# A state-space recurrence recut into units of four states by 32 channels, with all drives made on TensorE

## What was changed

Each tile's 16 states are cut into 16 units: a unit holds four states of 32 channels, one state in each quarter of the partitions. A unit's drive is made on TensorE alone by 16 products (four batches, four column quarters), the four quarters with different diagonals; GpSimd and the B rows in SBUF no longer take part. GpSimd weighs 15 of the 16 units of a tile, VectorE one. Four units are added by four products, one for each column quarter, with a 128x32 matrix `add_up` that sums the four state blocks. For the decays delta must lie four times over the partitions: each tile's delta is stored to device memory and loaded back four times into `spread`. The rings are 10 weighed states, 4 drives and 3 decays; PE makes drives three units ahead. Softplus takes its relu within one VectorE instruction, and the w_out rows load early. In the diff, lines that the change removes (all of them printed above) and the declarations of semaphores are left out, marked by "...".

```diff
@@ -1221,122 +1221,105 @@
                     x_dbl()
...
+def mixer_scan(nc, wd, a_neg, dsk, ident, bc_scratch, d_scratch, w_out, rows, places, u, gate, xd):
...
     with ExitStack() as ctx:
         st = Stage(nc, ctx, "s")
...
         TILES = G * DT
...
+        Q = 4
+        UNITS = Q * Q
+        RING, DRIVES, DECAYS = 10, 4, 3
+        at = lambda name, shape, place: nc.alloc_sbuf_tensor_at(f"s_{name}", shape, F32, offset=place)
+        diag = at("diag", [P, N, BG, L], places[0])
+        c_row = at("c_row", [P, Q, T], places[1])
+        spread = at("spread", [P, 2, Q, BANK], places[1] + 16 * 1024)
+        du_t = at("du_t", [P, 2, BG, P], places[2])
+        du = at("du", [P, BANK], places[2] + 4 * 1024)
+        add_up = at("add_up", [P, P // Q], places[2] + 6 * 1024)
+        b_turned = at("b_turned", [P, B, N], places[2] + 7 * 1024)
+        delta = st.sb("delta", [P, 2, BANK])
+        decay = st.sb("decay", [P, DECAYS, BANK])
+        state = st.sb("state", [P, RING, BANK])
         ps = st.ps("ps", [P, 8, BANK])
...
+        y_ps, drive, d_ps, turn_ps = ps[:, 0:2, :], ps[:, 2:2 + DRIVES, :], ps[:, 6, :], ps[:, 7, :]
...
+        spread_in = st.sems("spread_in0", "spread_in1")
         block = ctx.enter_context(nc.Block())
         by_batch = lambda t: t.rearrange("p (b l) -> p b l", l=L)
         cols_of = lambda t: slice(t // DT * BANK, (t // DT + 1) * BANK)
...
+        block_of = lambda j: slice(32 * j, 32 * j + 32)
+        steps = [(t, r // Q, r % Q, UNITS * t + r) for t in range(TILES) for r in range(UNITS)]
+        BY_DVE = 9
+        by_dve = lambda q: q % UNITS == BY_DVE
+        dve_units = lambda q: q // UNITS + (1 if q % UNITS > BY_DVE else 0)
+        soft_no = lambda t, i: 3 * t + i + 1
+        finish_no, close_no = (lambda t: 2 * t + 1), (lambda t: 2 * t + 2)
+        MID = TILES // G
+        LEAD = 3
         @block.sync
         def _(sp):
...
+            def load_row(g):
                 cols = slice(g * BANK, (g + 1) * BANK)
...
+                for i in range(Q):
+                    sp.dma_start(c_row[block_of(i), :, cols],
+                                 bc_scratch[N:2 * N, cols].rearrange("(k i) n -> i k n", i=Q)[i].partition_broadcast(32))\
+                      .then_inc(row_in[g], 16)
+            def spread_delta(t):
+                sp.wait_ge(delta_out, t + 1)
+                sp.dma_start(d_scratch[t], delta[:, t % 2]).then_inc(d_stored, 16)
+                sp.wait_ge(d_stored, 16 * (t + 1))
+                if t >= 2:
+                    sp.wait_ge(decayed, UNITS * (t - 1))
+                for i in range(Q):
+                    sp.dma_start(spread[block_of(i), t % 2], d_scratch[t].rearrange("(j c) n -> c j n", c=32))\
+                      .then_inc(spread_in[t % 2], 16)
+            load_row(0)
+            spread_delta(0)
+            load_row(1)
+            sp.dma_start(rows[:], w_out).then_inc(w_out_in, 16)
+            for t in range(1, TILES):
+                spread_delta(t)
+            sp.wait_ge(w_out_in, 16)
         @block.gpsimd
         def _(pool):
...
+            def first_diagonal(n):
+                nc.gpsimd.tensor_tensor(diag[:, n], ident[:].unsqueeze(1).to_broadcast([P, BG, L]),
+                                        b_turned[:, 0:BG, n].unsqueeze(2).to_broadcast([P, BG, L]),
+                                        ALU.mult).then_inc(diag_pool, 1)
             def make_du(t):
                 pool.wait_ge(delta_out, t + 1)
...
+                pool.wait_ge(du_turned, t)
+                nc.gpsimd.tensor_tensor(du[:], delta[:, t % 2], u[:, t % DT, cols_of(t)], ALU.mult).then_inc(du_out, 1)
+            def weigh(t, k, q):
+                pool.wait_ge(scanned, q + 1)
+                s = state[:, q % RING]
+                nc.gpsimd.tensor_tensor(s, s, c_row[:, k, cols_of(t)], ALU.mult).then_inc(pool_weighed, 1)
+            pool.wait_ge(b_turned_out, 1)
+            for n in range(2 * Q, 3 * Q):
+                first_diagonal(n)
+            for t, k, j, q in steps:
+                if q % UNITS == 0 and t % DT == 0:
+                    pool.wait_ge(row_in[t // DT], 16 * Q)
+                if not by_dve(q):
+                    weigh(t, k, q)
+                if q % UNITS == 6 and t + 1 < TILES:
                     make_du(t + 1)
...
         @block.scalar
         def _(act):
@@ -1344,132 +1327,108 @@
             def size_delta(t):
                 act.wait_ge(d_made, t + 1)
...
+                if t >= 2:
+                    act.wait_ge(du_out, t - 1)
+                    act.wait_ge(d_stored, 16 * (t - 1))
+                nc.scalar.activation(delta[:, t % 2], d_ps, ACT.Abs).then_inc(soft_out, 1)
+                act.wait_ge(soft_out, soft_no(t, 0))
+                nc.scalar.activation(delta[:, t % 2], delta[:, t % 2], ACT.Exp, scale=-1.0).then_inc(soft_out, 1)
             def log_delta(t):
...
+                act.wait_ge(soft_out, soft_no(t, 1))
+                nc.scalar.activation(delta[:, t % 2], delta[:, t % 2], ACT.Ln, bias=1.0).then_inc(soft_out, 1)
             def empty_du(t):
                 act.wait_ge(du_turned, t + 1)
                 if t >= 2:
...
+                    act.wait_ge(driven, UNITS * (t - 1))
+                nc.scalar.copy(du_t[:, t % 2], by_batch(turn_ps)).then_inc(du_t_out, 1)
+            def make_diagonal(n, g):
                 if g:
...
+                    act.wait_ge(driven, UNITS * (MID - 1) + Q * (n // Q + 1))
                 for b in range(BG):
...
+                    nc.scalar.activation(diag[:, n, b], ident[:], ACT.Copy,
+                                         scale=b_turned[:, BG * g + b, n:n + 1]).then_inc(diag_act, 1)
+            size_delta(0)
+            log_delta(0)
+            act.wait_ge(b_turned_out, 1)
+            make_diagonal(3 * Q, 0)
+            make_diagonal(3 * Q + 1, 0)
+            empty_du(0)
+            make_diagonal(3 * Q + 2, 0)
+            make_diagonal(3 * Q + 3, 0)
             act.wait_ge(a_ready, 2)
...
+            act.wait_ge(zeroed, 2)
+            for t, k, j, q in steps:
+                r = q % UNITS
+                if r == 0:
+                    act.wait_ge(spread_in[t % 2], 16 * Q * (t // 2 + 1))
+                if q >= DECAYS:
+                    act.wait_ge(scanned, q - DECAYS + 1)
+                nc.scalar.activation(by_batch(decay[:, q % DECAYS, :])[:, :, 1:], by_batch(spread[:, t % 2, j, :])[:, :, 1:],
+                                     ACT.Exp, scale=a_neg[:, Q * (t % DT) + j, k:k + 1]).then_inc(decayed, 1)
+                if r == 1 and t + 1 < TILES:
+                    size_delta(t + 1)
+                if r == 3 and t + 1 < TILES:
                     log_delta(t + 1)
...
+                if r == 10 and t + 1 < TILES:
                     empty_du(t + 1)
...
+                late = q - UNITS * (MID - 1) - Q
+                if 0 <= late < UNITS and late % Q < 2:
+                    make_diagonal(late, 1)
         @block.vector
         def _(dve):
             dve.memset(xd[XD:P, :], 0.0).then_inc(zeroed, 1)
...
+            dve.memset(by_batch(decay[:].rearrange("p r n -> p (r n)"))[:, :, 0:1], 0.0).then_inc(zeroed, 1)
+            dve.tensor_reduce(add_up[:], ident[:].rearrange("p (i c) -> p c i", i=Q), AX.X, ALU.add).then_inc(add_up_out, 1)
             dve.wait_ge(a_ready, 1)
             dve.tensor_scalar(a_neg[:], a_neg[:], -1.0, None, ALU.mult).then_inc(a_ready, 1)
             dve.wait_ge(xd_turned, 1)
...
+            dve.tensor_copy(b_turned[:], drive[:, 0:2, :].rearrange("p r (b x) -> p (r b) x", x=P)[:, :, DTR:DTR + N])\
                .then_inc(b_turned_out, 1)
...
+            def make_diagonal(n, g):
+                if g:
+                    dve.wait_ge(driven, UNITS * (MID - 1) + Q * (n // Q + 1))
+                dve.tensor_tensor(diag[:, n], ident[:].unsqueeze(1).to_broadcast([P, BG, L]),
+                                  b_turned[:, BG * g:BG * g + BG, n].unsqueeze(2).to_broadcast([P, BG, L]),
+                                  ALU.mult).then_inc(diag_dve, 1)
+            def add_delta(t):
+                dve.wait_ge(soft_out, soft_no(t, 2))
+                dve.scalar_tensor_tensor(out=delta[:, t % 2], in0=d_ps, scalar=0.0, in1=delta[:, t % 2], op0=ALU.max,
                                          op1=ALU.add).then_inc(delta_out, 1)
...
             dve.wait_ge(b_turned_out, 1)
...
+            make_diagonal(0, 0)
+            make_diagonal(1, 0)
+            add_delta(0)
+            dve.wait_ge(delta_out, 1)
+            dve.tensor_tensor(du[:], delta[:, 0], u[:, 0, cols_of(0)], ALU.mult).then_inc(du_out, 1)
+            for n in range(2, 2 * Q):
+                make_diagonal(n, 0)
+            def scan(q):
+                dve.wait_ge(decayed, q + 1)
+                dve.wait_ge(driven, q + 1)
+                if q >= RING:
+                    dve.wait_ge(summed, (q - RING) // Q + 1)
+                made = drive[:, q % DRIVES, :] if by_dve(q) else state[:, q % RING]
```

(202 more changed lines are left out.)

89 lines of the change are left out of this document (6 added, 83 removed).

## What the kernel has to compute

```python
A = -jnp.exp(A_log)
x_dbl = u @ w_x
dt, B, C = jnp.split(x_dbl, [DTR, DTR + N], axis=-1)
delta = jax.nn.softplus(dt @ w_dt)
deltaA = jnp.exp(delta[..., None] * A)
deltaBu = delta[..., None] * B[:, :, None, :] * u[..., None]

def step(h, ab):
    a, bu = ab
    h = a * h + bu
    return (h, h)
...
y = jnp.einsum('bldn,bln->bld', hs, C) + u * D
return y * jax.nn.silu(res) @ w_out
```

## The kernel as it stood

| | value |
|---|---|
| time, median of 3 runs | 2008.9 us (2008.45 to 2009.35) |
| profiled execution, its span | 2006.3 us |
| busy share of the span: PE, VectorE, ScalarE, GpSimd | 96%, 71%, 45%, 63% |
| stage of the recurrence, first to last work | 1286.7 to 1691.9 us |
| first even scan starts, last one starts | 1297.5, 1684.3 us |
| busy between 1340 and 1480 us: PE, VectorE, ScalarE, GpSimd | 135.8, 139.2, 94.7, 129.2 of 140 us |
| scans, even and odd (L1450, L1458) | 128 of 1.224 us, 128 of 1.197 us |
| idle of VectorE ahead of the even scans | 8.2 us in all |
| decay on ScalarE (L1395) | 128 of 0.705 us |
| B and C rows into the partitions, DMA | 48 transfers of 256 KB |

### Profiler output for the unedited kernel

One profiled execution on the slowest core, in us unless ns is written; L12 is line 12 of the kernel. 1 busy time (PEld: TensorE's weight loads), 2 busy tenths in 40 slices (PEclk: granted clock), 3 DMA queues, 4 the chain that ended last, 5 costly groups with the idle time before them and its releaser, 6 DMA issues. The chain is left out here.

```text
span 2006.3 us, 38867 instructions
## 1 busy us (share of the span) xinstructions
PE 1927.8 (96%) x15364; PEld 1415.1 (71%) x15364; DVE 1421.6 (71%) x1474; ACT 898.3 (45%) x1209; POOL 1266.6 (63%) x995
## 2 busy tenths in 40 slices
PE   6989999999999999999998889899999999999998
PEld 5867777777777777777775568555555554768886
DVE  4126777677777777677777837399999998538675
ACT  4124444444444444444434644466676664533340
POOL 4127777777777777777768931189989996325210
PEclk9999999999999999999998999999999999999999
DMA  5546565556555555556544320310040003111201
GB/s 195 163 137 177 158 185 168 176 167 181 179 164 174 174 177 163 179 157 191 161 143 154 122 66 1 80 50 1 1 126 1 1 1 102 43 43 63 95 11 42
DMA packets 180549, 229.31 MB, mean 114 GB/s; under 512 B 21488, under 2 KB 111920, under 8 KB 174224
## 3 DMA queue, kind: packets, MB, share of 16 engines
q1 hardware_dynamic: 180368, 226.82, 36.9%
HBM read 153.18 MB, written 73.56 MB: 113 GB/s over the span
## 5 line engine op out<-in xcount | busy, mean ns | idle before, releaser
L611 ACT ACTIVATE a_pt<-a_shift 128x2048 f32<-128x2048 f32 x128 | 245.2, 1915 | 468.9 <-PE a_o L920 454.7
L529 POOL TENSOR_TENSOR a_half<-a_pt 128x1024 f32<-128x1024 f32 x128 | 307.0, 2399 | 233.5 <-ACT a_pt L611 225.6
L723 DVE TENSOR_TENSOR a_shift<-a_s,a_neg_rows 128x2048 f32<-128x2048 f32 x113 | 259.0, 2292 | 92.2 <-ACT a_neg_rows L622 92.2
L710 DVE TENSOR_REDUCE a_top<-a_s 128x128 f32<-128x2048 f32 x113 | 259.0, 2292 | 40.1 <-PE a_s L877 40.0
L836 PE MATMUL a_pj<-l_x_hi,l_w_hi 128*128 128x512 f32 x448 | 208.2, 465 | 0.0
L520 POOL TENSOR_TENSOR l_x_lo<-a_raw,l_x_hi 128x512 fp32r<-128x512 f32 x120 | 155.1, 1293 | 80.6 <-ACT l_x_hi L598 80.6
L1319 POOL TENSOR_TENSOR s_even_drive<-s_du,l_rows 128x512 f32<-128x512 f32 x128 | 162.8, 1272 | 63.0 <-DMA s_c_row<-bc_scratch 60.4
L1327 POOL TENSOR_TENSOR s_odd_seen<-s_odd_state,s_c_row 128x512 f32<-128x512 f32 x128 | 162.3, 1268 | 35.1 <-DVE s_odd_state L1458 15.9
L1519 PEld LDWEIGHTS s_ps<-s_diag,s_du_t 128*128 128x128 f32 x1024 | 136.0, 194 | 62.5 <-issue 62.5
L837 PE MATMUL a_pj<-l_x_hi,l_w_lo 128*128 128x512 f32 x448 | 177.3, 396 | 0.0
L838 PE MATMUL a_pj<-l_x_lo,l_w_hi 128*128 128x512 f32 x448 | 177.1, 395 | 0.0
(11 more groups left out here) (276 smaller groups left out, 4054.1 us busy)
## 6 DMA issues: line engine op xcount, KB each, us to landing
kv_scratch<-a_k_new SPq DMA_DIRECT2D x128, 256.0 KB, 2.4
kv_scratch<-a_v_new SPq DMA_DIRECT2D x128, 256.0 KB, 3.5
a_stack<-kv_scratch SPq DMA_DIRECT2D x512, 64.0 KB, 2.4
a_v<-kv_scratch SPq DMA_DIRECT2D x32, 1024.0 KB, 6.3
a_raw<-in_ctx SPq DMA_DIRECT2D x120, 256.0 KB, 3.6
a_q_stack<-q_scratch SPq DMA_DIRECT2D x128, 64.0 KB, 2.1
s_c_row<-bc_scratch SPq DMA_DIRECT2D x32, 256.0 KB, 6.1
e_ew_raw<-in_ew SPq DMA_DIRECT2D x8, 1024.0 KB, 4.8
```

What stands on the lines that cost most here:

```text
L529: nc.gpsimd.tensor_tensor(half[:], w[:, 0:2], w[:, 2:4], ALU.add).then_inc(halved, 1)
L611: nc.scalar.activation(pt_head(g, p), shift[:].rearrange("p (i n) -> p i n", n=BANK), ACT.Exp).then_inc(exped, 1)
L710: dve.tensor_reduce(top[:], s_ps[:].rearrange("p i n -> p (i n)").rearrange("p (k q) -> p q k", q=L), AX.X, ALU.max).then_inc(blocked, 1)
L723: dve.tensor_tensor(shift[:].rearrange("p (k q) -> p k q", q=L), s_ps[:].rearrange("p i n -> p (i n)").rearrange("p (k q) -> p k q", q=L), ...
```

## Measured

The edit cost 1.2% of the run time.

The changed kernel takes 2031.86 us (2029.63 to 2033.69) against 2008.87 us before, measured side by side: ratio 1.0116, 95% interval 1.0103 to 1.0129. It is 23 us slower.

A forecast was written before the change was run, and what follows sets the result against it. VectorE bounds the recurrence, with GpSimd and TensorE nearly level: 347 us of tiles, 5 us later diagonals, 14 us start and 6 us end give 372 us against 405, so 1976 us, range 1953 to 2002 us.

The forecast's parts named there:

- VectorE sets the pace, with 20.4 us of work a tile: In the recurrence: VectorE's 16 scans, 17.8 us, plus one weighing, softplus sum and closing steps, about 2.6 us.
- GpSimd at 19.7 us and TensorE at 20 to 21 us a tile keep up: In each tile: GpSimd's 15 weighings and one du product, and TensorE's drives and additions, stay nearly level with VectorE.
- The wait at the logarithm: At ScalarE's softplus: two table loads and the logarithm against three scans of lead, about 1.3 us lost a tile.
- the sum of VectorE's waits: Over the stage: only the logarithm's wait of 1.3 us a tile, making 21.7 us a tile, 347 us in all.
- The start of the stage: Before the first scan: 14 us against 10.8 before, as delta now goes through device memory.
- The way to slower that the forecast named: TensorE's fixed order waits out GpSimd products of 1.27 us, drives run dry: 26.8 us a tile, 2058 us; slower 0.10.
- the end of the stage: Behind the last scan of the recurrence: 6 us.

## Looking back

### Why the prediction was wrong

The forecast was 33 us faster, 1976 us; measured was 23 us slower, 2031.86 us. The main cause is a wait that the forecast did not have. In nearly every tile ScalarE stands about 3.0 us before the next tile's delta product, the TensorE product from which that delta is made, because TensorE issues it late. The decays behind it are not made meanwhile, and VectorE, out of decays, stands 2.29 us. The emptied ring of decays then makes the stall at the logarithm 2.25 us instead of 1.58 us. With that one product issued four units earlier and nothing else changed, the kernel took 1986.65 us, 45 us less than the change and 1.0% less than the kernel before (ratio 0.9883 to 0.9916).

Point by point:

- VectorE sets the pace, with 20.4 us of work a tile: the work was right, the pace was not. Two stalls, 2.29 and 2.25 us, leave 20.7 us of the 25.3 us that a tile without further waits takes. But VectorE was busy for only 115.2 of 140 us in the middle of the stage, where it had been for 139.2 us before.
- GpSimd at 19.7 us and TensorE at 20 to 21 us a tile keep up: right for GpSimd, whose products took 20.2 us a tile and which waited 92 us in all for scans, and TensorE was even overestimated. Two units of drives take 1.95 us with the tail; with the additions, turns and delta product an estimate from such rows is about 19 us, at the full clock. With half of the drive products left out the kernel took 2017.28 us, 14.6 us less, mostly because the delta product passed sooner (first stall 1.47 us instead of 2.29 us), and not the 110 us that less TensorE work would give if it were the limit.
- The wait at the logarithm, forecast at 1.3 us a tile: the mechanism was right, the size was not. It is 1.58 us in the kernel with the earlier product, where from the first table load to the next finished decay 4.0 us pass and only 2.4 us of scans are left to VectorE, not the 3.3 us of three scans that the forecast counted. It is 2.25 us in this kernel, where the wait before has used up more of the ring. With the logarithm replaced by an Exp, so without its table loads, the kernel took 1993.18 us.
- The step that failed is the sum of VectorE's waits. The forecast counted one wait of 1.3 us a tile, 20 us in all; once the scans ran, VectorE waited 69.4 us for decays: 33.1 us in the stall that was not forecast, 32.6 us at the logarithm and 3.7 us in small waits. The diff shows the missed one: ScalarE's abs, the first step of the next tile's delta, stands after the second decay of a tile, and TensorE's delta product at step 0 of the same tile, behind a drive that itself waits for the last scan of the tile before. The forecast followed ScalarE's table loads but did not ask when its input was ready.
- The start of the stage, 14 us forecast: 16.5 us measured, 10.8 us before. Delta was ready at 1293.4 us, and its four copies had landed in all partitions only at about 1302.3 us, 8.9 us by way of device memory; a table load of 1.28 us stood behind them.
- The way to slower that the forecast named, TensorE waiting out GpSimd's weighings, did not occur: TensorE's additions waited 3.8 us for GpSimd in the whole stage, nearly all of it at the very end of the stage.

The sum closes: 69.4 less 20 us of waits is about 49 us, the start adds 2.5 us, and VectorE's own work and the end of the stage about 3 us. That is 55 of the 56 us by which the forecast missed.

Two behaviours of the engines carry this. ScalarE takes its work strictly in the order written: while it stood 2.96 us before abs, the decay behind it, whose input was there and whose slot came free at about 1429.3 us, at the end of the last scan of the tile before, was not made until 1433.10 us. The Trainium skill, "PSUM — Partial Sum Buffer", section "Engine vs sequencer instructions", says that the queues of ScalarE, VectorE and GpSimd are strict FIFO (first in, first out). The trace agrees, with this wait of 2.96 us. And a swap of tables costs 1.28 us each way: logarithm and both loads take 3.24 us in the timeline, from 1434.43 to 1437.67 us. The Trainium skill, "ScalarE: Activation LUTs", section "What ACT_TABLE_LOAD costs", has 1283 ns for the load, which is also the mean of the 32 loads between the logarithm and the decays here, and about 1380 ns of drain beside it, of which the trace shows nothing: here the load starts 0.01 us after the decays before it have ended, and the decays after the second load start 0.01 us behind it. The measurement decides.

A deeper ring was no cure for the missed wait. With five decays instead of three (and eight weighed states instead of ten) and nothing else changed the kernel took 2031.49 us, because ScalarE just waited longer for the product (63.3 instead of 42.1 us in all). Once the product came early, the same rings brought the time from 1986.65 to 1977.2 us (ratio to before 0.9849, 0.9833 to 0.9866). So against the kernel before, with the product moved, the change was worth 20 of the 33 us forecast, and with the deeper ring of decays 30 us. That this last time is close to the 1976 us forecast is luck: the forecast had three decays and a stall at the logarithm, and this kernel has five decays and 0.88 us a tile of another wait, for an addition.

### What to carry to other kernels

When engines are nearly level and joined by short rings, follow each in-order queue through one period and ask of every instruction when its input is issued by the other engine; a producer's side job placed too late stops the consumer's main job behind it. A ring hides a wait only if the engine that fills it can run ahead past every other wait in its order, so mend the order first and deepen the ring afterwards. One stall also makes the next one longer, as it empties what should have hidden it: here 1.58 us became 2.25 us.

### What the runs showed of the hardware

The second stall of a tile left TensorE idle for about 2.4 us (2.39 and 2.40 us in two tiles), and the granted clock fell behind it. In the kernel with the earlier product TensorE idled 0.63 us at most at this point, and the clock stayed at 1.00 in the windows there. The windows of the kernel after, two with the clock down and one later (columns: window, length, PE, PEld, DVE, ACT and POOL busy with counts, granted clock, DMA share, GB/s), have:

```profile
1414.00:1416.00 2.00, 1.58 (x32) 1.41 (x32) 2.00 (x4) 1.05 (x2) 1.27 (x1) 0.64 0.14 42
1416.00:1418.00 2.00, 2.00 (x44) 1.71 (x40) 2.00 (x4) 0.84 (x2) 1.36 (x2) 0.51 0.27 96
...
1420.00:1422.00 2.00, 1.97 (x62) 1.50 (x51) 1.97 (x3) 0.31 (x1) 2.00 (x3) 1.00 1.02 258
```

The granted clock of 0.51 is the lower level, 1.2 GHz, and the 32 weight loads of a unit took 1.41 to 1.48 us there against 0.81 us at full clock. It cost little: VectorE ran on without a wait through these windows. Some units later, in 7 of the 16 tiles, a third wait of 0.3 to 0.8 us followed, 3.7 us in all, which the steady tiles of the kernel with the earlier product do not have. That the low clock brings it is not shown.

Quarter-column products with 32 stationary columns run side by side in fp32. A unit's 16 products show as 32 instructions; 128 of them, four units, ran in 3.68 us in the kernel with the earlier product, 29 ns each. The first line is of the kernel before, 8 instructions over the full width; the second is of the kernel after, 32 over a quarter of it, in nearly the same time:

```profile
1402.26 1.05 PE L1519 MATMUL s_ps<-s_diag,s_du_t 128*128 128x128 f32 x8
...
1422.56 1.08 PE L1497 MATMUL s_ps<-s_diag,s_du_t 128*32 128x128 f32 x32 [0.18 <-DVE s_state L1426]
```

The Trainium skill, "TensorEngine Tiling (Array Packing)", section "Performance Considerations", gives fourfold column tiling for 32 columns, and the trace agrees: four times the instructions in 1.08 instead of 1.05 us.
